# Attention layer on one core: class units with values, register products and register turns moved in the step table

## The chip, the cores and the metric

The kernel runs on one core of a Trainium2 chip. The metric is the device time of one execution in microseconds (us); lower is better. TensorE (PE) multiplies matrices, with its weight loads (PEld) as a separate record. VectorE (DVE) takes maxima and small elementwise work. ScalarE (ACT) computes exponentials and copies. GpSimd (POOL) has some subtractions. SyncE (SP) issues the DMAs. The engines run apart from each other and meet at semaphores.

## The reference

The input x has 8 batches of 256 tokens by 128 features, and every attention has 16 heads of 8 features. Three residual stages follow one another: causal self attention with low-rank weight additions, cross attention within a window of 64 tokens to either side, and the class attention:

```
qkv = (x @ W_qkv).reshape(Bx, Nx, 3, H, D)
sim = (qg_n[None, None] * q_n).sum(-1).mean(-1)      # tokens after the first 5
sim = (sim - sim.min()) / (sim.max() - sim.min())
pos = sim > 0.9
x_pos = masked_attn(pos)      # keys: the 5 register tokens and those in pos
x_neg = masked_attn(~pos)     # keys: the 5 register tokens and the others
reg_out = (x_pos[:, :REG] + x_neg[:, :REG]) * 0.5
tok_out = jnp.where(pos[:, :, None, None], x_pos[:, REG:], x_neg[:, REG:])
out = jnp.concatenate([reg_out, tok_out], axis=1).reshape(Bx, Nx, Cx)
return out @ W_proj + b_proj
```

So a token of the class attention sees the keys of its own class. The 5 register tokens need two attentions, whose mean is taken. The change concerns only the order of work in this third stage.

## The kernel before

The work is cut into units: one batch of one stage. A unit has two halves of 8 heads, and a half is one slot g of a software pipeline with 8 steps, p = 0 to 7. Even slots are the first half of a unit, odd slots the second. PE, ACT and DVE each walk over the same slots and steps in the same order, which is written out by hand, and wait for one another by semaphores.

In a class slot every step has a **pair** (`both_passes`): two matmuls of the second pass of head c of this half (L592, into one of two banks of `ps_b`) and two of the first pass of a head two slots ahead (L598, into one of three banks of `ps_a`), interleaved. ACT takes the exponential of `ps_b` (L924, into a ring of 12 buffers). DVE takes the row maximum of `ps_a` (L989). Pair c waits for exponential c-2 and for the maximum three chunks back. Step 7 has a ninth chunk of the first pass, for the register queries (L653).

Around the pairs lie tasks, each at the step that the table `PLACES` gives, one table for the even and one for the odd slots of a kind of unit:

- `values_a`, `values_b`: attention values of heads 0 to 3 of this half, and of heads 4 to 7 of the half before (L674, 16 small products). `copy_out` is ACT's copy of both (L930).
- `max_rows`: the split maxima (POOL, L381 and L382) of the next half are turned on PE (L701), copied by ACT (L862), stored, and loaded into the stacks by SP (L475, L483, L487).
- `reg_scores` (L780, exponential L904), `reg_values` (L790, copy L908), `reg_turn` (L797, then DVE L1091 and L1092): the register tokens' second attention. `reg_turn` belongs to the half before.
- `values` (L753, copy L896): value projection of the next unit.
- `turn_out` (L761, DVE L1066 to L1076), `turn_heads` (L767, copy L901), `project` (L771, DVE L1084): the way out of a unit.

All of these except the values passes and `copy_out` share two PSUM banks ("bench"). The k-th task of the whole program takes bank k mod 2 and waits until task k-2 was taken out of it (semaphores `cleared`). On each engine a step has first its pair, exponential or maxima, then `values_b` and `values_a` (PE) or `copy_out` (ACT), then the bench tasks in the fixed order of `bench_tasks`. DVE copies the register queries of the next but one half (L1106) at step 1, after that step's maximum. There are 8 class units. Seven have pairs in all 16 steps, and the last has second passes alone.

Of the kernel before, what the change touches and what calls it, by code (L numbers as in the profile page):

```python
# [24 lines left out]
def layer_kernel(nc: bass.Bass, x, ctx_1024, L0_attn_wq, L0_attn_aq, L0_attn_bq, L0_attn_wk, L0_attn_ak,  # L25
# [38 lines left out]
    def live(u):  # L64
# [13 lines left out]
             reg_scores=2, reg_turn=0, reg_values=6, stats3=7, copy_out=3, values_b=0, values_a=7),  # L78
        dict(max_rows=0, turn_x3=3, qk3=5, part2=4, part3=4, q_tokens=5, turn_out=5, values=7, reg_scores=5,
             reg_turn=4, reg_values=7, scale3=1, stats=3, scale=7, copy_out=2, values_b=0, values_a=7)),  # L80
        CROSS: (
        dict(max_rows=0, turn_x=1, turn_ctx=1, qk=5, part2=7, part3=7, turn_out=4, turn_heads=6, project=7,
             reg_scores=2, reg_turn=0, reg_values=6, stats3=7, copy_out=2, values_b=1, values_a=7),
        dict(max_rows=1, turn_x3=4, qk3=6, part2=7, part3=7, q_tokens=6, turn_out=7, values=7, reg_scores=5,
             reg_turn=4, reg_values=7, scale3=1, stats=3, scale=7, copy_out=3, values_b=2, values_a=7)),
        CLASS: (
        dict(max_rows=0, turn_x=1, turn_ctx=1, qk=3, part2=5, part3=5, turn_out=4, turn_heads=6, project=7,
             reg_scores=3, reg_turn=2, reg_values=5, stats3=7, copy_out=1, values_b=0, values_a=7),
        dict(max_rows=1, turn_x3=3, qk3=5, part2=6, part3=5, q_tokens=5, turn_out=7, values=5, reg_scores=4,
             reg_turn=3, reg_values=6, scale3=1, stats=4, scale=7, copy_out=2, values_b=2, values_a=7)),  # L90
    }

    def places(g):
# [1257 lines left out]
```

## Time and profile before

| what | us |
|---|---|
| median of 3 runs (500.99 to 509.66) | 508.39 |
| the profiled execution, its own time | 504.97 |
| its span, first to last instruction | 503.2 |
| PE busy / DVE busy / ACT busy / POOL busy | 419.7 / 360.0 / 288.8 / 163.3 |
| mean granted clock of PE, share of full speed | 0.934 |

The difference of own time and span is launch and end. The class stage is the last part of the span, from about 345 us. Busy times are over the whole span and say nothing of which engine ends a wait in this stage; that is read from the stage's own rows.

### The profile page before, as it was taken

Reading aid. Unit: us, or ns where it says so; the run is one execution under the profiler, and the core shown is the slowest. Engines: PE = TensorE matmul, PEld = TensorE weight load, DVE = VectorE, ACT = ScalarE, POOL = GpSimd, SP = SyncE. Lnnn points to the kernel's source line nnn. Section 1 sums busy time; section 2 is a strip of 40 time slices with the busy share of each in tenths; the row PEclk is TensorE's granted clock in tenths of the full one; section 3 lists DMA queues with packets and bytes.
Section 4 is the critical chain, followed back from the end, with each engine's and each line's share of the span. In section 5 each row is a group of like instructions: output and inputs, shape, how many; then the busy total and the mean of one; then the engine's idle time right before and its main releaser. Section 6 shows DMA issues by size and latency. Waiting matters only on the chain.

```text
span 503.2 us, 13282 instructions
## 1 busy us (share of the span) xinstructions
PE 419.7 (83%) x4724; PEld 264.2 (52%) x4738; DVE 360.0 (72%) x934; ACT 288.8 (57%) x667; POOL 163.3 (32%) x302
## 2 busy tenths in 40 slices
PE   4468989798998998899899987643798998899886
PEld 3246666566666666567667665321244444444442
DVE  4276768587766786978988974635888869888922
ACT  2216666676676575676576656620266757676763
POOL 4902334643333354645646555410000000000000
PEclk9998999999999999999999999855588879999989
DMA  4454745542543343544555522470211311221000
GB/s 109 107 124 110 158 96 140 120 92 74 129 99 79 87 101 82 136 106 121 136 130 129 129 68 66 107 145 6 69 38 37 81 47 40 80 61 36 17 14 12
DMA packets 63156, 44.28 MB, mean 88 GB/s; under 512 B 10034, under 2 KB 61556, under 8 KB 61556
## 3 DMA queue, kind: packets, MB, share of 16 engines
q1 hardware_dynamic: 62564, 43.21, 35.7%
q8 instruction: 39, 0.64, 0.6%
q10 hardware_dynamic: 528, 0.22, 0.2%
q14 instruction: 25, 0.20, 0.1%
HBM read 22.62 MB, written 20.53 MB: 86 GB/s over the span
## 4 chain that ended last, share of the span: by engine, by line
PE 48%; DVE 16%; DMA 15%; issue 9%; ACT 6%; SPq 4%; POOL 3%; ACTq 0%; POOLq 0%; DVEq 0%
PE ps_v L674 11%; DMA stk<-part_scr 10%; DVE nm L989 7%; PE ps_b L592 6%; PE ps_a L629 4%; PE ps_b L584 4%; DMA max_scr<-mt 3%; PE bench L761 2%; PE bench L736 2%; PE ps_a L643 2%; SPq L503 2%; ACT pr L924 2%; PE bench L771 2%; PE bench L737 2%; PE bench L753 2%
## 5 line engine op out<-in xcount | busy, mean ns | idle before, releaser
L989 DVE TENSOR_REDUCE nm<-ps_a 128x2 f32<-128x512 f32 (+2 forms) x368 | 218.1, 627 | 50.3 <-PE ps_a L629 39.8
L924 ACT ACTIVATE pr<-ps_b 128x384 f32<-128x384 f32 (+1 forms) x384 | 196.2, 530 | 75.4 <-PE ps_b L584 39.4
L674 PE MATMUL ps_v<-pr,vv 128*32 128x256 f32 (+2 forms) x1536 | 92.7, 361 | 2.8 <-POOL pr L1211 2.0
L584 PE MATMUL ps_b<-stk 99*128 99x192 bf16 (+2 forms) x512 | 84.5, 248 | 6.1 <-ACT pr L924 3.9
L629 PE MATMUL ps_a<-stk 96*128 96x192 bf16 (+2 forms) x512 | 80.8, 250 | 6.3 <-DMA stk<-part_scr 5.7
L1211 POOL TENSOR_SCALAR_AFFINE_SELECT pr<-pr 128x256 f32<-128x256 f32 (+1 forms) x128 | 63.7, 530 | 43.2 <-ACT pr L924 43.2
L1205 POOL TENSOR_SCALAR_AFFINE_SELECT pr<-pr 128x1024 f32<-128x1024 f32 x32 | 35.2, 1101 | 77.5 <-ACT pr L924 77.5
L674 PEld LDWEIGHTS ps_v<-pr,vv 128*32 128x32 f32 x1536 | 41.8, 112 | 33.0 <-issue 13.8
L598 PE MATMUL ps_a<-stc 50*128 50x256 bf16 x256 | 51.7, 306 | 5.5 <-DMA stc<-cls_t 3.4
L629 PEld LDWEIGHTS ps_a<-stk 96*128 96x128 bf16 x512 | 48.7, 100 | 14.4 <-issue 0.8
L592 PE MATMUL ps_b<-stc 53*128 53x256 bf16 x256 | 50.0, 291 | 7.0 <-ACT pr L924 6.1
L584 PEld LDWEIGHTS ps_b<-stk 99*128 99x128 bf16 x512 | 42.7, 98 | 22.5 <-ACT pr L924 10.3
L643 PE MATMUL ps_a<-mask_w,identb 128*128 128x384 bf16 x128 | 42.0, 328 | 10.0 <-DMA stk<-part_scr 8.6
L381 POOL TENSOR_TENSOR nm<-nm 128x17 f32<-128x17 f32 x16 | 3.5, 219 | 137.3 <-DVE nm L989 137.3
L862 ACT ACTIVATE mt<-bench 48x128 bf16<-48x128 bf16 (+1 forms) x48 | 13.0, 270 | 38.9 <-PE bench L701 38.3
L761 PE MATMUL bench<-ident,ot 128*128 128x128 f32 x192 | 30.8, 284 | 4.4 <-DVE hx L1092 2.8
L930 ACT ACTIVATE ot<-ps_v 128x512 f32<-128x512 f32 x48 | 28.7, 597 | 7.2 <-PE ps_v L674 7.2
L592 PEld LDWEIGHTS ps_b<-stc 53*128 53x128 bf16 x256 | 15.7, 97 | 25.9 <-ACT pr L924 15.5
L761 PEld LDWEIGHTS bench<-ident,ot 128*128 128x128 f32 x192 | 20.8, 142 | 13.6 <-issue 6.2
L1227 POOL TENSOR_TENSOR rs<-ve,neg_half 128x2 f32<-128x2 f32 x24 | 16.9, 705 | 33.6 <-DVE ve L1014 23.8
L1041 DVE TENSOR_TENSOR rest<-bench,parts 128x512 f32<-128x512 f32 x16 | 11.0, 689 | 20.7 <-ACT parts L886 20.7
L896 ACT ACTIVATE vv<-bench 128x256 f32<-128x256 f32 x24 | 9.2, 384 | 27.8 <-PE bench L753 27.4
(156 smaller groups left out, 564.3 us busy)
## 6 DMA issues: line engine op xcount, KB each, us to landing
stk<-part_scr SPq DMA_DIRECT2D x32, 384.0 KB, 4.5
part_scr<-parts SPq DMA_DIRECT2D x48, 192.0 KB, 3.1
part_scr<-parts SPq DMA_DIRECT2D x48, 128.0 KB, 2.2
stc<-part_scr SPq DMA_DIRECT2D x32, 192.0 KB
part_scr<-parts SPq DMA_DIRECT2D x48, 64.0 KB, 1.9
stk<-max_scr SPq DMA_DIRECT2D x64, 6.0 KB
ct<-in_ctx_dram SPq DMA_DIRECT2D x8, 128.0 KB, 3.1
out_dram<-xr SPq DMA_DIRECT2D x8, 128.0 KB, 1.9
```

The source lines that it names most:

```text
L584: last = pe.matmul(ps_b[:, i % 2, at:at + b - a], stk[0:KB, buf, h, 1, t * P:(t + 1) * P], stk[0:KB, buf, h, 0, a:b], start=True, stop=True)
L592: return pe.matmul(ps_b[:, i % 2, S * t:S * (t + 1)], stc[r:r + KX, buf, h, 1, t * P:(t + 1) * P], stc[r:r + KX, buf, h, 0, :], start=True ...
L598: return pe.matmul(ps_a[:, no % 3, S * t:S * (t + 1)], stc[r:r + KC, buf, h, 0, t * P:(t + 1) * P], stc[r:r + KC, buf, h, 1, :], start=Tru ...
L629: return pe.matmul(dst, stk[0:KA, buf, h, 0, t * P:(t + 1) * P], stk[0:KA, buf, h, 1, a:b], start=start, stop=True, skip_group_check=True)
L643: pe.matmul(bank[:, 0:2 * WW], identb[:, :], mask_w[:, :, :].rearrange("p a b -> p (a b)"), start=True, stop=False, skip_group_check=True)
L674: last = pe.matmul(ps_v[32 * j:32 * j + 32, quad, a:b], vv[:, buf, t, h, :], pr[:, (i + j) % RING, at:at + b - a], start=(t == 0), stop=Tr ...
L761: last = pe.transpose(bench[:, GV * i:GV * (i + 1)], ot[:, g % 2, q, P * t:P * (t + 1)], ident[:, :])
L924: act.activation(pr[:, i % RING, 0:wd], ps_b[:, i % 2, 0:wd], ACT.Exp, scale=SCALE).then_inc(exp_done, 1)
L930: act.activation(ot[:, g % 2, :, :], ps_v[:, :, :], ACT.Copy).then_inc(ot_ready, 1)
L989: dve.tensor_reduce(dst, src, AX.X, ALU.max, negate=True).then_inc(max_taken, 1)
L1205: pool.affine_select(out=both, in_=both, compare_op=ALU.is_ge, fill=0.0, base=0, pattern=[[0, 4], [0, 2], [1, P]], channel_multiplier=-1). ...
L1211: last = pool.affine_select(out=v, in_=v, compare_op=ALU.is_ge, fill=0.0, base=base, pattern=[[0, 4], [s, m]], channel_multiplier=-s)
```

## The change

Six entries of the table for class units get another step. Nothing is added or removed in what is computed.

- even slots: `reg_turn` 2 to 0, `reg_values` 5 to 4;
- odd slots: `values` 5 to 4, `reg_turn` 3 to 1, `values_b` 2 to 1.

```diff
--- before.py
+++ after.py
@@ -85,9 +85,9 @@
              reg_turn=4, reg_values=7, scale3=1, stats=3, scale=7, copy_out=3, values_b=2, values_a=7)),
         CLASS: (
         dict(max_rows=0, turn_x=1, turn_ctx=1, qk=3, part2=5, part3=5, turn_out=4, turn_heads=6, project=7,
-             reg_scores=3, reg_turn=2, reg_values=5, stats3=7, copy_out=1, values_b=0, values_a=7),
-        dict(max_rows=1, turn_x3=3, qk3=5, part2=6, part3=5, q_tokens=5, turn_out=7, values=5, reg_scores=4,
-             reg_turn=3, reg_values=6, scale3=1, stats=4, scale=7, copy_out=2, values_b=2, values_a=7)),
+             reg_scores=3, reg_turn=0, reg_values=4, stats3=7, copy_out=1, values_b=0, values_a=7),
+        dict(max_rows=1, turn_x3=3, qk3=5, part2=6, part3=5, q_tokens=5, turn_out=7, values=4, reg_scores=4,
+             reg_turn=1, reg_values=6, scale3=1, stats=4, scale=7, copy_out=2, values_b=1, values_a=7)),
     }
```

On PE, in an odd slot, steps 1 to 3 (L592 and L598 twice each are a pair, L674 `values_b`, L701 `max_rows`, L797 `reg_turn`), what was there and what is there now:

```order
+L674 MATMUL ps_v<-pr,vv 32x256 x8
 L701 MATMUL bench<-identb,nm 51x128
-L592 MATMUL ps_b<-stc 128x256
-L598 MATMUL ps_a<-stc 128x256
-L592 MATMUL ps_b<-stc 128x256
-L598 MATMUL ps_a<-stc 128x256
-L674 MATMUL ps_v<-pr,vv 32x256 x8
-L592 MATMUL ps_b<-stc 128x256
-L598 MATMUL ps_a<-stc 128x256
-L592 MATMUL ps_b<-stc 128x256
-L598 MATMUL ps_a<-stc 128x256
 L797 MATMUL bench<-ident,otx 8x128 x2
```

`values_b`, `max_rows` and `reg_turn` now follow one another without a pair between them. The two pairs that stood there follow `reg_turn`.

On ACT, in the same odd slot, from the copy of the maxima rows (L862) on. L924 are exponentials, L930 `copy_out`, L904 and L908 the register steps, L896 the copy of the values. Before:

```order
L862 ACTIVATE mt<-bench 51x128
L924 ACTIVATE pr<-ps_b 128x512
L930 ACTIVATE ot<-ps_v 128x512
L924 ACTIVATE pr<-ps_b 128x512 x2
L904 ACTIVATE px<-bench 128x128
L924 ACTIVATE pr<-ps_b 128x512
L896 ACTIVATE vv<-bench 128x32x8
L924 ACTIVATE pr<-ps_b 128x512
L908 ACTIVATE otx<-bench 128x16
```

And now:

```order
L862 ACTIVATE mt<-bench 51x128
L924 ACTIVATE pr<-ps_b 128x512
L930 ACTIVATE ot<-ps_v 128x512
L924 ACTIVATE pr<-ps_b 128x512 x2
L904 ACTIVATE px<-bench 128x128
L896 ACTIVATE vv<-bench 128x32x8
L924 ACTIVATE pr<-ps_b 128x512 x2
L908 ACTIVATE otx<-bench 128x16
```

The copy of the values now stands ahead of exponential 5, which stood ahead of it.

On DVE, in an even slot (L1106 the register queries of step 1, L1091 and L1092 `reg_turn`, L1066 to L1076 `turn_out`). Before:

```order
L1106 COPY qxf<-stc 48x4x5 x2
L1106 COPY qxs<-stc 48x4x5 x2
L989 TENSOR_REDUCE nm<-ps_a 128x2
L1091 RECIPROCAL recx<-bench 8x8
L1092 SCALAR_TENSOR_TENSOR hx<-bench,recx 8x64
L989 TENSOR_REDUCE nm<-ps_a 128x2 x2
L1066 RECIPROCAL rec<-bench 128x16
```

And now:

```order
L1091 RECIPROCAL recx<-bench 8x8
L1092 SCALAR_TENSOR_TENSOR hx<-bench,recx 8x64
L989 TENSOR_REDUCE nm<-ps_a 128x2
L1106 COPY qxf<-stc 48x4x5 x2
L1106 COPY qxs<-stc 48x4x5 x2
L989 TENSOR_REDUCE nm<-ps_a 128x2 x3
L1066 RECIPROCAL rec<-bench 128x16
```

The register turn now comes ahead of maximum 1 and of the queries. Between the queries and `turn_out` there are three maxima and nothing else. The orders of POOL and of SP are the same as before.

## Rows read from the trace of the kernel before

**Rows 1.** Busy time in stretches of one unit each: us, PE, PEld, DVE, ACT, POOL, PEclk, DMA share, GB/s.

```profile
441.97:458.25 16.28, 14.67 (x241) 7.48 (x242) 14.37 (x38) 11.33 (x27) 0.87 (x4) 1.00 0.25 64
...
389.58:409.31 19.73, 18.75 (x243) 8.80 (x242) 14.85 (x38) 11.80 (x27) 0.87 (x4) 0.75 0.20 53
```

**Rows 2.** Timeline of PE, even slot: start, us, line, op, tile [idle before, releaser].

```profile
446.62 0.28 PE L592 MATMUL ps_b<-stc 53*128 53x256 bf16 x1
...
446.94 1.07 PE L674 MATMUL ps_v<-pr,vv 128*32 128x256 f32 x16
447.94 0.24 PE L701 MATMUL bench<-identb,nm 128*51 128x128 bf16 x1
448.12 0.28 PE L592 MATMUL ps_b<-stc 53*128 53x256 bf16 x1
...
448.35 0.27 PE L592 MATMUL ps_b<-stc 53*128 53x256 bf16 x1
...
448.66 0.38 PE L797 MATMUL bench<-ident,otx 128*8 128x128 f32 x2
449.20 0.28 PE L592 MATMUL ps_b<-stc 53*128 53x256 bf16 x1 [0.15 <-ACT pr L924]
...
449.52 0.36 PE L780 MATMUL bench<-qxs,stc 117*128 117x16 bf16 x8
450.17 0.28 PE L592 MATMUL ps_b<-stc 53*128 53x256 bf16 x1 [0.30 <-ACT pr L924]
...
451.03 0.65 PE L761 MATMUL bench<-ident,ot 128*128 128x128 f32 x4 [0.47 <-DVE hx L1092]
...
451.94 0.44 PE L790 MATMUL bench<-px,vv 128*32 128x8 f32 x32
452.31 0.28 PE L592 MATMUL ps_b<-stc 53*128 53x256 bf16 x1
...
453.06 0.41 PE L767 MATMUL bench<-ident,heads 128*128 128x128 f32 x2 [0.35 <-DVE heads L1076]
```

**Rows 3.** Timeline of PE, odd slots.

```profile
442.85 0.28 PE L592 MATMUL ps_b<-stc 53*128 53x256 bf16 x1
...
443.28 0.71 PE L753 MATMUL bench<-w,xt 128*128 128x128 f32 x4
...
456.00 0.24 PE L701 MATMUL bench<-identb,nm 128*51 128x128 bf16 x1
456.53 0.28 PE L592 MATMUL ps_b<-stc 53*128 53x256 bf16 x1 [0.30 <-ACT pr L924]
```

**Rows 4.** Timeline of ACT, the even slot.

```profile
447.05 0.60 ACT L924 ACTIVATE pr<-ps_b 128x512 f32<-128x512 f32 x1 [1.40 <-PE ps_b L592]
...
449.04 0.59 ACT L930 ACTIVATE ot<-ps_v 128x512 f32<-128x512 f32 x1
449.51 1.09 ACT L924 ACTIVATE pr<-ps_b 128x512 f32<-128x512 f32 x2
450.47 0.31 ACT L904 ACTIVATE px<-bench 128x128 f32<-128x128 f32 x1
```

**Rows 5.** Timeline of DVE, the even slot.

```profile
448.58 0.69 DVE L989 TENSOR_REDUCE nm<-ps_a 128x2 f32<-128x512 f32 x1 [0.42 <-PE ps_a L598]
...
450.55 0.18 DVE L1091 RECIPROCAL recx<-bench 8x8 f32<-8x8 f32 x1
...
450.91 1.27 DVE L989 TENSOR_REDUCE nm<-ps_a 128x2 f32<-128x512 f32 x2
452.10 0.23 DVE L1066 RECIPROCAL rec<-bench 128x16 f32<-128x16 f32 x1
```

**Rows 6.** Timeline of SP, the last load of maxima rows in an odd slot.

```profile
442.82 0.60 SPq L487 DMA_DIRECT2D qxs<-max_scr  x2
```

**Rows 7.** Busy time in stretches of 4 us, columns as in Rows 1.

```profile
396.00:400.00 4.00, 3.08 (x66) 1.61 (x60) 3.67 (x12) 3.17 (x8) 0.00 (x0) 0.95 0.09 16
...
416.00:420.00 4.00, 3.08 (x66) 1.58 (x62) 3.85 (x12) 3.22 (x8) 0.00 (x0) 1.00 0.12 19
```

## The prediction

> **What bounds the kernel now.** The page gives PE 83% of the span and DVE 72%, but as averages over three stages. The change touches only the third, so I read that stage unit by unit. The busy times of one unit come first [rows 1]. With the clock at full speed (1.00, the level of 2.4 GHz) a unit takes 16.28 us, of which PE works 14.67 and DVE 14.37. PE idles 1.61 us, DVE 1.91, and neither can be left alone. ACT works 11.33. Even if every wait of PE went, a unit could only become 14.67 long. That is the ceiling of any reordering: 7 full units by 1.61 is 11.3 us.
>
> Then I read the timelines of the three engines in the even slot [rows 2, 4, 5] and of PE in the odd one [rows 3]. A reader should see who holds PE. I count from start to start, which makes each wait some 0.08 longer than the bracket, since the tail of the matmul before is in it. In the even slot pair 3 waits 0.23 (448.66 + 0.31 to 449.20) and pair 4 waits 0.34, both for an exponential. `turn_out` waits 0.54 for the bank that DVE's register turn empties, and `turn_heads` 0.43 (452.31 + 0.32 to 453.06) for the heads from DVE. In the odd slot pair 2 waits 0.35 (456.00 + 0.18 to 456.53) and `values` 0.12 (442.85 + 0.31 to 443.28). Sum 2.01 a unit.
>
> Rows also give the price of a pair. With a task behind it, it takes 0.32 (446.62 to 446.94). With another pair behind it, it takes 0.23 (448.12 to 448.35) [rows 2]. So a run of pairs saves 0.09 for each task that no longer cuts it.
>
> **The change, PE's own work.** No instruction is added or removed. In an odd slot the pairs stood in seven runs: 0-1, 2, 3, 4, 5, 6, 7. Now they are four: 0-1, 2-3-4, 5-6, 7. In an even slot there were seven: 0, 1-2, 3, 4, 5, 6, 7. Now there are five: 0, 1-2-3, 4, 5-6, 7. That is 5 x 0.09 = 0.45 less work in each unit. The Trainium skill, TensorEngine Tiling (Array Packing), Key Properties, states a mechanism for this: changing the tiling mode drains TensorE. The 0.23 against 0.32 agrees with it. By that rule alone each unit would keep the whole 0.45.
>
> **The waits, odd slot.** I walk on from pair 0 at 0 with these spacings: `values_b` 1.00, `max_rows` 0.18, `reg_turn` 0.31, `reg_scores` 0.31, `values` 0.65 (0.71 less its tail), `reg_values` 0.37. An exponential starts 0.43 after its pair (446.62 to 447.05), frees its bank 0.63 after its start, and lets the next ACT instruction start after 0.48 [rows 2 to 4]. `values_b` starts at 0.55 and needs no new exponential, so pair 2's wait of 0.35 goes. Pair 2 starts at 2.04 and pair 3 at 2.27. Pair 4 needs exponential 2, which starts at 2.47 and is done at 3.10, so it waits 0.60. That is the price of the gathering: for 1.5 us ACT got nothing, and then three pairs come at once for two banks. `reg_turn` is now early, so the 0.12 of `values` goes. On ACT the copies for the register scores (0.16) and for the values (0.32) now both stand ahead of exponential 5, which starts at 4.88. Pair 7 waits for it until 5.51, 0.21 of wait. The slot ends at 7.51, against 7.45 now. Work fell by 0.28 and waits rose by 0.34.
>
> **The waits, even slot.** Time 0 is pair 0 again. DVE ends maximum 0 at 1.54 (448.58 less 0.42) and stood idle 0.42 until pair 1 gave maximum 1 [rows 5]. Now `reg_turn` (0.31 on PE) stands ahead of pair 1, which starts at 1.81 instead of 1.50. DVE uses the hole for the register turn (0.36, 450.55 to 450.91), which stood in its busiest stretch. So DVE gains 0.36 and loses 0.31, about nothing. `turn_out`'s wait of 0.54 for DVE goes. But pair 3 now waits 0.60 for exponential 1 and pair 4 waits 0.33 for exponential 2, as `copy_out` (0.47, 449.04 to 449.51) stands between them. `reg_values` in step 4 waits 0.35 for the register exponential of step 3 (0.31 long, [rows 4]), where a whole pair and `turn_out` used to cover it. `turn_out`, queued behind, is ready for DVE 0.11 after its three maxima (0.61 each). `turn_heads` still waits for the heads, now 0.51. Sum of waits 1.79 against 1.54, and work is 0.18 less. Net +0.08.
>
> **What is moved past what.** `reg_turn` in the even slot takes the bank of `turn_out` of the slot before. DVE has emptied it 0.6 before PE comes there, so that wait costs nothing. If DVE were later it would cost up to the 0.31 of that task. In the odd slot `max_rows` comes 0.43 later (behind `values_b`, less one pair's start and wait), and with it SP's store and loads. The last load was issued until 443.42 [rows 6], and its rows are needed at pair 0 at 446.62 [rows 2], 3.2 later. The slack covers 0.43 if a load lands in under 2.8. No row shows the landing itself. If it doesn't, at most the 0.43 is paid each unit, and nothing can be gained there. I take 0, since the rows show no wait of this pair for a DMA.
>
> **The sum.** A unit at full clock: -0.46 work, +0.59 waits, so +0.14. Six such units make +0.8. One of the seven ran at a mean clock of 0.75 and took 19.73 with only 0.98 of idle [rows 1]. There PE is the bound, waits are mostly covered, and 0.45 is saved, call it -0.5. The last unit has second passes alone. ACT bounds it, and I take 0 (bounds -0.7, pair 2's wait gone twice, and +0.7). Together +0.3 on the profiled execution's 504.97, so 505.3. That execution lies 3.4 below the median of 508.39. The four times shown have a mean of 506.0 and run from 500.99 to 509.66. I forecast 506.5.
>
> **Rivals.**
> - *The starts stay saved.* If the pairs of a run find ACT ready, because exponentials start sooner than I place them, the waits stay at 2.01 and the 0.45 is kept, over 7 units 3.2 us, giving 503. For it: the drain rule above. Against: exponential 2 can't start before pair 2, and that is the whole wait.
> - *ACT becomes the bound (slower).* Its place is the gap from exponential 1 to exponential 2 in both slots. If pairs in a run are no shorter after `reg_turn`, and each wait of 0.60, 0.33 and 0.35 adds in full while DVE's lost 0.31 comes back as a wait of `turn_heads`, a unit pays 0.6 more: +4.2, giving 510.5. It decides when DVE starts `turn_out` of the even slot later than about 6.0 after pair 0 (5.48 now, 452.10 less 446.62, and 5.57 by my walk).
> - *The clock.* In the 4 us to 400 PE was busy 3.08 and its clock began to fall (0.95). The rest of that unit ran slow, at the level of 1.2 GHz in part. In the 4 us to 420, with the same 3.08, nothing fell [rows 7]. One such fall cost 19.73 - 16.28 = 3.45 us [rows 1]. Both lie at the even slot's waits. The change puts 1.8 of waits there instead of 1.5. Three more falls in seven units would cost 10.3 and be slower by 2%: 517. All falls gone would give 3 to 7 back: 500. The Trainium skill, TensorE: Matmul & The Clock Gate, Part 1, has the clock follow how busy PE has lately been. Rows with equal busy time and different outcomes agree only in part.
> - *It does not do what it says.* `reg_turn` could stand waiting at its new place, for its bank. With the margin of 0.6 I give this 1 in 50, at +1.5: 508.
>
> **Chances.** Forecast 0.60, starts saved 0.13, ACT bound 0.12, more falls of the clock 0.08, fewer 0.05, bank 0.02. The range of 500 to 512.5 leaves out the worst clock case and the edges of the others, about 0.2, and has the spread of the runs in it. Two per cent, about what a measurement of this kernel can tell from no change, is 10 us: faster means under 498.2, slower over 518.6. Waits alone can't reach either. The clock can, and bigger savings if the walk missed a wait that goes. I give 0.07, 0.83 and 0.10.
>
> **What would show it.** In a unit's PE timeline: pair 4 of the odd slot and pair 3 of the even slot wait about 0.5 each for L924. L753 and L761 no longer wait for L1092. L790 of the even slot waits about 0.3 for L904. PE's busy time in a unit falls by 0.4 or so and the unit stays within 0.3 of 16.28. DVE's idle time ahead of L1066 in the even slot is short. The forecast is wrong if a unit at full clock is under 15.9 or over 16.8, if L592 waits for a DMA, or if the number of slow stretches changes.

## The result and the profile after

The changed kernel took 513.33 us (median of 6 executions, 510.39 to 523.58), the kernel before 508.37 (500.99 to 513.21). The ratio is 1.0135, 95% interval 1.0085 to 1.0184. By the ratio it is slower by 6.9 us, less than 2%, and its median is outside the forecast range of 500 to 512.5. Unless said otherwise a ratio compares only the fast executions of a kernel, those within 1.5% of its fastest one. The medians are 5.0 us apart. Run again, the ratio was 1.0171 (1.0105 to 1.0238). The table shows five changed entries, not the six named with the change.

Busy times of the changed kernel in stretches of one class unit, from `project` to `project` (us, PE, PEld, DVE, ACT, POOL, PEclk, DMA share, GB/s):

```profile
392.36:408.93 16.57, 14.34 (x244) 7.61 (x241) 14.47 (x38) 11.21 (x26) 0.87 (x4) 1.00 0.24 63
408.93:425.50 16.57, 14.34 (x245) 7.61 (x241) 14.56 (x38) 11.21 (x26) 0.87 (x4) 1.00 0.25 63
425.50:444.12 18.62, 16.81 (x244) 8.56 (x240) 14.78 (x38) 11.28 (x26) 1.30 (x6) 0.84 0.23 56
444.12:462.52 18.40, 16.25 (x245) 8.36 (x241) 14.56 (x37) 11.28 (x26) 0.87 (x4) 0.87 0.21 56
462.52:480.41 17.89, 15.66 (x245) 8.24 (x241) 14.32 (x37) 11.21 (x26) 0.44 (x2) 0.92 0.05 13
```

Against [rows 1] a unit at full clock takes 16.57 instead of 16.28. PE works 14.34 instead of 14.67 and idles 2.23 instead of 1.61. So PE's work became less, as forecast for gathered pairs, and the waits took more than that. Three of these five units ran partly at the lower level of the clock.

The PE timeline of the even slot answers [rows 2]:

```profile
417.09 0.28 PE L592 MATMUL ps_b<-stc 53*128 53x256 bf16 x1
...
417.41 1.07 PE L674 MATMUL ps_v<-pr,vv 128*32 128x256 f32 x16
418.41 0.24 PE L701 MATMUL bench<-identb,nm 128*51 128x128 bf16 x1
418.58 0.38 PE L797 MATMUL bench<-ident,otx 128*8 128x128 f32 x2
418.90 0.28 PE L592 MATMUL ps_b<-stc 53*128 53x256 bf16 x1
...
419.98 0.28 PE L592 MATMUL ps_b<-stc 53*128 53x256 bf16 x1 [0.47 <-ACT pr L924]
...
420.95 0.28 PE L592 MATMUL ps_b<-stc 53*128 53x256 bf16 x1 [0.29 <-ACT pr L924]
...
421.70 0.44 PE L790 MATMUL bench<-px,vv 128*32 128x8 f32 x32 [0.36 <-ACT px L904]
422.07 0.66 PE L761 MATMUL bench<-ident,ot 128*128 128x128 f32 x4
...
423.75 0.41 PE L767 MATMUL bench<-ident,heads 128*128 128x128 f32 x2 [0.47 <-DVE heads L1076]
```

`values_b`, `max_rows` and `reg_turn` stand together. L761 no longer waits for L1092. In its place `reg_values` (L790) waits 0.36 for the register exponential (L904), and `turn_out` stands behind it. DVE then takes up `turn_out` (L1066) 5.67 us after pair 0, against 5.48 before [rows 5]:

```profile
422.76 0.26 DVE L1066 RECIPROCAL rec<-bench 128x16 f32<-128x16 f32 x1 [0.16 <-PE bench L761]
```

In the odd slot the forecast wait of pair 4 is there too:

```profile
411.84 0.27 PE L592 MATMUL ps_b<-stc 53*128 53x256 bf16 x1
...
412.68 0.28 PE L592 MATMUL ps_b<-stc 53*128 53x256 bf16 x1 [0.47 <-ACT pr L924]
```

Where the clock fell shows in the stretches of 4 us, in the columns of [rows 7]:

```profile
432.00:436.00 4.00, 4.00 (x57) 1.91 (x55) 2.90 (x10) 1.65 (x6) 0.44 (x2) 1.00 0.52 133
436.00:440.00 4.00, 2.88 (x56) 1.89 (x56) 3.13 (x10) 2.80 (x7) 0.00 (x0) 0.77 0.13 25
440.00:444.00 4.00, 3.95 (x34) 1.46 (x30) 2.95 (x7) 2.06 (x4) 0.43 (x2) 0.50 0.35 90
```

In the stretch with the even slot's waits PE is busy 2.88 of 4 us. The clock falls within it (0.77) and is at 0.50 in the next. In the kernel before, the two stretches at these waits had 3.08, one with a fall and one without [rows 7].

### The profile page after: what moved, and what is told of

Its sections match the earlier page's. It is cut to its first block, busy times and chain, and to the rows that moved or that the text cites. A ratio compares the mean times of both kernels' runs of the same rounds, so it can differ in the third digit from the quotient of the medians.

```text
span 514.6 us, 13282 instructions
## 1 busy us (share of the span) xinstructions
PE 424.3 (82%) x4724; PEld 269.9 (52%) x4738; DVE 360.5 (70%) x934; ACT 287.3 (56%) x667; POOL 162.9 (32%) x302
## 4 chain that ended last, share of the span: by engine, by line
PE 44%; DMA 18%; DVE 13%; ACT 10%; issue 9%; SPq 4%; POOL 3%; ACTq 0%; POOLq 0%; DVEq 0%
DMA stk<-part_scr 12%; PE ps_v L674 10%; DMA max_scr<-mt 5%; DVE nm L989 4%; ACT pr L924 4%; PE ps_a L629 4%; PE ps_b L592 4%; PE ps_b L584 3%; PE bench L761 3%; PE bench L736 2%; PE bench L771 2%; PE ps_a L643 2%; ACT ot L930 2%; PE bench L737 2%; POOL pr L1211 2%
## 5 line engine op out<-in xcount | busy, mean ns | idle before, releaser
L924 ACT ACTIVATE pr<-ps_b 128x384 f32<-128x384 f32 (+1 forms) x384 | 195.0, 533 | 85.9 <-PE ps_b L592 42.3
L674 PE MATMUL ps_v<-pr,vv 128*32 128x256 f32 (+2 forms) x1536 | 93.3, 363 | 2.4 <-POOL pr L1211 1.7
L584 PE MATMUL ps_b<-stk 99*128 99x192 bf16 (+2 forms) x512 | 86.1, 252 | 6.3 <-ACT pr L924 3.7
L674 PEld LDWEIGHTS ps_v<-pr,vv 128*32 128x32 f32 x1536 | 41.9, 112 | 32.9 <-issue 15.1
L592 PE MATMUL ps_b<-stc 53*128 53x256 bf16 x256 | 46.8, 293 | 12.2 <-ACT pr L924 11.5
L584 PEld LDWEIGHTS ps_b<-stk 99*128 99x128 bf16 x512 | 43.7, 100 | 23.4 <-ACT pr L924 10.2
L598 PE MATMUL ps_a<-stc 50*128 50x256 bf16 x256 | 49.1, 306 | 4.8 <-DMA stc<-cls_t 3.4
L862 ACT ACTIVATE mt<-bench 48x128 bf16<-48x128 bf16 (+1 forms) x48 | 13.0, 270 | 44.0 <-PE bench L701 43.8
L761 PE MATMUL bench<-ident,ot 128*128 128x128 f32 x192 | 32.1, 292 | 1.4 <-ACT ot L930 1.3
L592 PEld LDWEIGHTS ps_b<-stc 53*128 53x128 bf16 x256 | 16.7, 98 | 31.2 <-ACT pr L924 20.3
L930 ACT ACTIVATE ot<-ps_v 128x512 f32<-128x512 f32 x48 | 28.6, 597 | 3.1 <-PE ps_v L674 3.1
L761 PEld LDWEIGHTS bench<-ident,ot 128*128 128x128 f32 x192 | 21.7, 147 | 9.1 <-issue 5.9
L1066 DVE RECIPROCAL rec<-bench 128x16 f32<-128x16 f32 x48 | 12.1, 252 | 19.0 <-PE bench L761 18.6
```

Source lines behind the costliest of these rows:

```text
L584: last = pe.matmul(ps_b[:, i % 2, at:at + b - a], stk[0:KB, buf, h, 1, t * P:(t + 1) * P], stk[0:KB, buf, h, 0, a:b], start=True, stop=True)
L592: return pe.matmul(ps_b[:, i % 2, S * t:S * (t + 1)], stc[r:r + KX, buf, h, 1, t * P:(t + 1) * P], stc[r:r + KX, buf, h, 0, :], start=True ...
L598: return pe.matmul(ps_a[:, no % 3, S * t:S * (t + 1)], stc[r:r + KC, buf, h, 0, t * P:(t + 1) * P], stc[r:r + KC, buf, h, 1, :], start=Tru ...
L674: last = pe.matmul(ps_v[32 * j:32 * j + 32, quad, a:b], vv[:, buf, t, h, :], pr[:, (i + j) % RING, at:at + b - a], start=(t == 0), stop=Tr ...
L761: last = pe.transpose(bench[:, GV * i:GV * (i + 1)], ot[:, g % 2, q, P * t:P * (t + 1)], ident[:, :])
L924: act.activation(pr[:, i % RING, 0:wd], ps_b[:, i % 2, 0:wd], ACT.Exp, scale=SCALE).then_inc(exp_done, 1)
```

## Theories and how they are told apart

A **fall** is a stretch at the lower level of the clock. I call **half-clock time** of an execution 2 x (1 - mean clock) x span. It is the time at the lower level if all else was at the full one. The means below are over all executions of a kernel but two outliers (clock 0.811, and one of 1217 us). In the kernel before, 109 executions had 69.8 us on average, and each us of it cost 0.35 to 0.42 us of time (fits over four sets of executions). Some 24 to 26 us of it lie in the first class unit and 22 to 44 before it, in all 18 profiles. The **full units** below are those between the first and the sixth `project` of the class stage, five in each profile.

- Theory A: longer waits (0.29 a unit), and beside them more falls of the clock from more idle PE time.
- Theory B: beside the 0.29 a unit all is chance.
- Theory C: the number of falls hangs on the length of a unit.
- Theory D, later E: the falls hang on one place, the wait after pair 4 of the even slot.

## Experiments: both kernels again, and the parts

**b_again**: the kernel before, unchanged.

> The kernel before once more, for a second profile and more executions. A class unit at full clock takes 16.28 us as before. Theory A (the change costs in two parts, 0.29 us in each of seven units by the waits for exponentials, and the rest by longer stretches at the lower clock) and theory B (all of the rest of the 5 us is chance between executions) both expect a ratio of 1.00 here; how far the mean clock differs between executions (0.934 in the first profile) shows what chance alone does.

Ratio 0.9971 (0.9929 to 1.0013), unit 16.28, half-clock time 67 us. One of its units had a fall. Chance moves one execution by several us, but not the ratio.

**a_again**: the changed kernel, unchanged.

> The changed kernel once more. Both theories: 16.57 us for a class unit at full clock. Theory A: ratio 1.01, and a mean clock below that of the kernel before in most executions (0.926 to 0.932 against 0.934 and up). Theory B: ratio about 1.004, which is seven units by 0.29 us alone, and clocks as before.

Ratio 1.0171. Half-clock time 85 us here and 75 in the first six, against 70 of before. Theory B falls. Falls were seen in five units of its profile, as in this one:

```profile
426.28:444.70 18.42, 16.61 (x244) 8.36 (x240) 14.56 (x37) 11.29 (x26) 0.97 (x5) 0.86 0.22 57
```

**odd_only**: even slots as before. Against the changed kernel:

```diff
-             reg_scores=3, reg_turn=0, reg_values=4, ...
+             reg_scores=3, reg_turn=2, reg_values=5, ...
```

> Only the odd slots' part: values 4, reg_turn 1, values_b 1. Walk: the odd slot takes 7.52 instead of 7.45, the even one stays 8.83, a unit 16.35. Theory A: ratio 1.001 to 1.004, since the waits of the even slot, where the clock fell, are as before. If the odd slot's gathering is the dear part: unit above 16.5 and ratio about 1.01.

The unit is 16.35, exactly the walk. The ratio is 1.0119 (1.006 to 1.0177) with half-clock time 76 us over four executions, more than the 1.004 of my expectation. The waits of its even slot are those of the kernel before, so they do not explain the rise.

**even_only**: odd slots as before. Against the kernel before:

```diff
-             reg_scores=3, reg_turn=2, reg_values=5, ...
+             reg_scores=3, reg_turn=0, reg_values=4, ...
```

> Only the even slots' part: reg_turn 0, reg_values 4. The even slot takes 9.05 us instead of 8.83 (what the changed kernel showed), the odd one 7.45: a unit 16.50. Theory A (more falls of the clock because PE idles more in the even slot's waits): falls at least as many as in the changed kernel, ratio 1.01 or more. Theory C (how many falls there are hangs on the length of a unit, not on its idle time): falls too, since the length moved. If falls come by chance: ratio 1.003.

Ratio 1.0334 (1.0284 to 1.0383), the worst of all, with half-clock time 100 us. All five of its full units in the profile had falls:

```profile
390.74:409.30 18.56, 17.05 (x245) 8.55 (x241) 14.79 (x38) 11.38 (x26) 1.30 (x6) 0.84 0.22 56
```

**no_rv**: the changed kernel with `reg_values` of even slots back in step 5.

```diff
-             reg_scores=3, reg_turn=0, reg_values=4, ...
+             reg_scores=3, reg_turn=0, reg_values=5, ...
```

> The changed kernel with reg_values of the even slots back in step 5. By my walk its wait for the register exponential (0.43 us) goes; turn_out of the even slot is ready early again and DVE sets the pace: even slot 8.85, a unit 16.37. Theory A: falls fewer than in the changed kernel, ratio about 1.005. Theory C: as odd_only, whose unit was 16.35: ratio about 1.01.

Ratio 1.0026 (0.999 to 1.0062). One number of the five takes nearly the whole loss away:

```profile
386.14:402.46 16.32, 14.37 (x244) 7.50 (x241) 14.38 (x38) 11.21 (x26) 0.87 (x4) 1.00 0.24 63
```

PE idles 1.95 here, more than the 1.61 of before, and no full unit had a fall. So theory A is wrong as I had put it: the sum of idle time does not decide.

**rv_only**: the kernel before with `reg_values` 4, nothing else.

```diff
-             reg_scores=3, reg_turn=2, reg_values=5, ...
+             reg_scores=3, reg_turn=2, reg_values=4, ...
```

> The kernel before with reg_values of the even slots in step 4 instead of 5, and nothing else. Theory D (this move alone does most of the harm: it puts a wait for the register exponential into the slot's idle stretch): a unit of 16.5 us or more, more stretches at the lower clock, ratio above 1.01. Theory C (length of the unit alone): the ratio follows the unit's length, and if that stays at 16.3 us the ratio is 1.00.

Ratio 1.0264 (1.017 to 1.0359), half-clock time 93 us, from four executions. Over all executions of both kernels the ratio of the means is lower, 1.018. A wait and three units:

```profile
401.78 0.44 PE L790 MATMUL bench<-px,vv 128*32 128x8 f32 x32 [0.47 <-DVE hx L1092]
```

```profile
405.57:421.87 16.30, 14.57 (x244) 7.56 (x240) 14.48 (x38) 11.32 (x26) 0.87 (x4) 1.00 0.25 64
421.87:439.17 17.30, 15.99 (x245) 8.12 (x241) 14.79 (x38) 11.38 (x26) 0.88 (x5) 0.90 0.21 61
439.17:457.38 18.21, 16.90 (x245) 8.37 (x241) 14.56 (x37) 11.39 (x26) 1.29 (x6) 0.85 0.22 57
```

At full clock the unit is 16.30, 0.02 longer than before. Length can't be the cause here, and my expectation of 16.5 or more was wrong. Nearly all of the loss is the clock. The wait is not the one that theory D named either: L790 waits 0.47 for L1092, just as L761 did in its place [rows 2], and not for the register exponential.

**rt_even_only**: the kernel before with `reg_turn` 0 in even slots.

```diff
-             reg_scores=3, reg_turn=2, reg_values=5, ...
+             reg_scores=3, reg_turn=0, reg_values=5, ...
```

> The kernel before with reg_turn of the even slots in step 0 instead of 2, and nothing else. From no_rv (16.31) and odd_only (16.35, of which the odd slot's part is 0.07) a unit should take 16.24 to 16.26 us. Theory D: falls of the clock as before or fewer, ratio 1.00. If this move were the harmful one: ratio above 1.01.

Ratio 1.0035 (0.9983 to 1.0087), unit 16.25. No fall in a full unit, though half-clock time (68 us) is about that of before. In the profile 17 us at the lower clock lay in the last unit.

**rs_early**: the changed kernel with the register exponential ready in time.

```diff
-             reg_scores=3, reg_turn=0, reg_values=4, ...
+             reg_scores=2, reg_turn=0, reg_values=4, ...
```

> The changed kernel with reg_scores of the even slots in step 2 instead of 3, so that the register exponential is ready when reg_values comes in step 4. Walk: no wait of L790 for L904, the even slot 8.85 us, a unit 16.37. Theory D: the loss of the change goes almost wholly, ratio 1.003. If the place of reg_values and not its wait is the cause: unit 16.57 and ratio 1.01 or more.

Ratio 1.0023 (0.9974 to 1.0072), unit 16.31, no falls in full units. `reg_values` still stands in step 4. So the step of `reg_values` alone is not the harm. PE waits 0.59 ahead of pair 4 instead, and L790 follows without a wait:

```profile
403.48 0.28 PE L592 MATMUL ps_b<-stc 53*128 53x256 bf16 x1 [0.59 <-ACT pr L924]
...
403.80 0.44 PE L790 MATMUL bench<-px,vv 128*32 128x8 f32 x32
```

## Experiments: length and idle time alone

These issue some matmuls of a pair once more than needed. The results are the same and no task moves.

**busy**: the changed kernel, pair 3 of odd and pair 2 of even slots twice.

```diff
+                if c == (3 if g % 2 else 2):
+                    class_scores(g, c, 0)
...
                 class_scores(g, c, 0)
```

> The changed kernel with the four matmuls of one pair issued twice, just ahead of the long wait: pair 3 of odd slots and pair 2 of even slots. By my walk both lie in a wait of 0.60 us, so a unit at full clock stays at 16.57 us while PE is busy 0.7 to 0.9 us more in it. Theory A with idle PE as the cause of the falls: fewer stretches at the lower clock, ratio to before about 1.004. If the falls don't hang on PE's idle time in these waits: ratio as for the changed kernel, 1.01.

The unit stayed at 16.57 and PE worked 14.8. Still the ratio was 1.016 (1.0098 to 1.0223). 0.4 us more of PE work did not bring the ratio down. In the even slot it halved the wait of pair 3 (0.47 to 0.25), and the wait of 0.36 ahead of L790 was untouched.

**pad**: the kernel before, six matmuls more in odd slots.

```diff
+                if g % 2 and c == 6:
+                    for t in (0, 1, 0):
+                        class_scores(g, c, t)
+                        class_first(g + 2, i, c2, t)
```

> The kernel before with six matmuls of pair 6 in odd slots issued once more than needed, 0.32 us of PE work that nothing hides and no new wait: a unit 16.6 us with PE busy 15.0. Theory A (idle time in the waits brings the falls): falls as in the kernel before or fewer, ratio 1.004 from seven units by 0.32. Theory C (the length of a unit against the clock's own rhythm): more falls, as in the changed kernel, ratio 1.01.

Ratio 1.0198 (1.0149 to 1.0248), unit 16.62, half-clock time 84 us. A longer unit with no new wait came with more half-clock time, as theory C had it. But its profile has no more of it in the full units (6.8 us) than those of before (10.3 and 3.4). A fall of 17 us lies in the last unit.

**no_rv_pad**: `no_rv` with the same six matmuls.

> The no_rv kernel, which showed no fall of the clock in its full units, with the six redundant matmuls of pad in its odd slots: a unit of about 16.63 us, as long as that of pad, but with the shallower idle stretch of no_rv in its even slots. Theory D (the depth of the idle stretch in the even slot is needed for a fall): no more falls than no_rv, ratio 1.007. Theory C (length alone): falls as in pad, ratio 1.02.

Ratio 0.9997 (0.9948 to 1.0046), no falls in full units. But the unit was 16.40 and not 16.63, since waits absorbed most of the work. So this tells little on length. Half-clock time was 62 us, less than that of before, although the unit is 0.12 longer. **pad_rt** repeats it on `rt_even_only`.

> The rt_even_only kernel, which has no wait after pair 4 of the even slots and showed no fall in its full units, with the six redundant matmuls of pad in its odd slots: a unit of about 16.57 us. Theory E: no falls in the full units, ratio 1.004 from the length alone. Theory C (a longer unit brings falls by itself): as pad, ratio 1.02.

The unit was 16.58, as planned, and none of the five full units had a fall:

```profile
440.45:457.02 16.57, 14.93 (x250) 7.78 (x246) 14.41 (x38) 11.39 (x26) 0.87 (x4) 1.00 0.24 63
...
473.60:491.22 17.62, 16.30 (x231) 7.98 (x227) 8.92 (x25) 11.54 (x26) 0.87 (x4) 0.88 0.05 12
```

The ratio is 1.0092 (1.0025 to 1.0158), below `pad` and above the 1.004 of length alone, which its interval still holds. The clock fell in the last unit (last row), and half-clock time was 74 us.

**rv_busy**: `rv_only` with pair 4 of even slots twice, 0.21 us of work just ahead of the wait.

```diff
+                if g % 2 == 0 and c == 4:
+                    for t in range(2):
+                        class_scores(g, c, t)
+                        class_first(g + 2, i, c2, t)
```

> The rv_only kernel (reg_values of even slots in step 4, unit 16.30 us, ratio 1.026) with pair 4 of the even slots issued twice, 0.21 us of PE work just ahead of the wait of 0.47. Theory E (the idle time at this very place lets the clock fall): the unit stays at 16.3 to 16.4 us, its wait there is 0.26, and the falls go: ratio 1.00 to 1.01. If the falls hang on where reg_values stands and not on idle time: ratio still about 1.025.

Filling this wait takes the falls away. The ratio went from 1.0264 to 1.0006 (0.9962 to 1.0051), over all executions from 1.018 to 0.999, and half-clock time from 93 to 65 us. The unit is unchanged at 16.30:

```profile
416.89 0.44 PE L794 MATMUL bench<-px,vv 128*32 128x8 f32 x32 [0.25 <-DVE hx L1096]
```

```profile
404.38:420.68 16.30, 14.79 (x249) 7.76 (x245) 14.48 (x38) 11.43 (x26) 0.87 (x4) 1.00 0.23 65
...
436.98:453.28 16.30, 14.79 (x249) 7.76 (x245) 14.39 (x38) 11.43 (x26) 0.87 (x4) 1.00 0.26 64
```

**b_busy**: the same four matmuls in the kernel before.

> The kernel before with pair 4 of the even slots issued twice, 0.21 us of PE work in its wait of 0.47 ahead of turn_out. Theory E: a unit of 16.28 us as before and fewer falls than the kernel before itself has in some executions, ratio 0.992 to 1.00. If filling the wait does nothing: 1.00, with as much slow time as before (some 69 us an execution).

Ratio 0.9939 (0.9892 to 0.9986), half-clock time 64 us. By this ratio useless work makes the kernel before 3 us faster. Over all executions the ratio of the means is 0.995, and its resampled interval (0.990 to 1.000) reaches 1. So a slowdown is ruled out, and the gain is likely but not certain.

**a_fill**: the same in the changed kernel.

> The changed kernel, nothing moved back, with pair 4 of the even slots issued twice in the wait of 0.36 us ahead of reg_values. Theory E: the unit stays at 16.57 to 16.6 us, its falls of the clock go, and what is left of the loss is seven units by 0.29 us and the last unit: ratio 1.004 to 1.006, with slow time as in rv_busy (65 us an execution). If the falls of the changed kernel come from its other waits: ratio still 1.013 or more.

Median 510.35 against 508.45 of before on that chip, which is 1.004. There is no interval, as one execution of the kernel before there was 1.5% faster than all the others. Half-clock time was 67 us against 75 and 85 without the filling. The full units stayed at 16.56 with no fall:

```profile
406.74:423.30 16.56, 14.55 (x248) 7.80 (x244) 14.54 (x38) 11.32 (x26) 0.88 (x4) 1.00 0.24 64
```

Taken together: 18 profiles of 16 kernels. In the even slot PE can wait at three places in a row: ahead of pair 3, ahead of pair 4, and ahead of the task behind pair 4. I add up these three waits for the full units.

| sum of the three waits, us | profiles | lower clock in the five full units |
|---|---|---|
| 0.90 to 0.92 | both of before, `busy`, `odd_only`, `rv_only`, `pad` | 3.4 to 13.5 us |
| 1.12 to 1.13 | both of after, `even_only` | 13.6 to 18.7 us |
| 0.70 to 0.77 | `no_rv`, `no_rv_pad`, `rs_early`, `rt_even_only`, `pad_rt`, `rv_busy`, `b_busy`, `a_fill` | none |
| 0.34 to 0.62 | `v2` (below) | none |

The wait behind pair 4 by itself (theory E) does not sort them. `v2` keeps 0.34 to 0.62 of it, unfilled, and had no fall. The sum of the three sorts all 18, but I found it afterwards and no kernel was built to test it. It does not say how much the clock falls: `rv_only` has the same three waits as the kernel before, and 93 us of half-clock time against 70.

## A version that beats both

**v2** moves `values_b` of even slots to 1, and in odd slots `values_b` to 1, `reg_turn` to 2 and `copy_out` to 3, from the table before.

> A version that should beat both: even slots with values_b 1 (maximum 1 reaches DVE 0.4 us sooner); odd slots with values_b 1, reg_turn 2, copy_out 3 (pair 2 no longer waits, and exponential 3 is not behind the copy). Walk: even slot 8.4, odd slot 7.1 to 7.3, a unit 15.5 to 15.7. Seven units give -4 to -5 us: ratio 0.99. Theory A: falls no more than before, as idle PE time is under 1.1 us a unit. Theory C: can't say, as the length moves the other way.

Ratio 0.9904 (0.9867 to 0.994), 498.06 us. The unit is 15.5, DVE idles 1.3 and PE 0.8 of it, and no full unit had a fall. Pairs 3 and 4 no longer wait, but the wait behind pair 4 is still there:

```profile
429.91 0.66 PE L761 MATMUL bench<-ident,ot 128*128 128x128 f32 x4 [0.34 <-DVE hx L1092]
```

```profile
418.25:433.69 15.44, 14.69 (x244) 7.47 (x241) 14.13 (x38) 11.18 (x26) 0.87 (x4) 1.00 0.26 67
433.69:449.14 15.45, 14.68 (x245) 7.44 (x241) 14.13 (x38) 11.18 (x26) 0.87 (x4) 1.00 0.27 67
```

## Why the prediction was wrong, point by point

- **PE's own work.** Forecast -0.46 a unit, measured 14.67 to 14.34, -0.33. Pairs in a run are 0.23 apart, as forecast from [rows 2] (411.61 to 411.84). The sign held, and the size was 0.13 too big, perhaps as I counted tails of matmuls as waits. The drain that the Trainium skill, TensorEngine Tiling (Array Packing), Key Properties, states (a change of mode drains TensorE) fits the saving, but it did not decide the time.
- **Odd slot.** Forecast +0.06, measured +0.07 (`odd_only`). The wait of pair 4 for L924 is where it was placed.
- **Even slot.** Forecast +0.08, measured +0.22 (16.57 less 16.28 and 0.07). The mis-sized term is `reg_values`. I gave its wait 0.35, and 0.36 was measured, but my walk had DVE start `turn_out` at 5.57 after pair 0, and it started at 5.67. `no_rv` shows that on top of the other moves this one is worth 0.26 of the unit (16.57 against 16.31): the delay went through `turn_out`, DVE and `turn_heads` to the slot's end. Without them it is worth 0.02 (`rv_only`).
- **Low-clock unit.** Forecast -0.5. At the same mean clock of 0.84 a unit took 18.62, and 18.39 in the profile of before. Nothing was saved.
- **Last unit.** Forecast 0 within 0.7. From the sixth `project` to the seventh, which holds its even slot, it took 15.30 in `b_again`, 16.09 in `rv_busy` and 16.04 in `rs_early`, all without a fall. So with `reg_values` in step 4 this unit takes 0.7 to 0.8 more. My bound of +0.7 was at its edge.
- **The clock.** This was the step that failed. The sum had no term for falls of the clock. I had them as a rival at 0.08, at the right place, and argued from [rows 7] that equal busy time had given different outcomes. Half-clock time rose from 69.8 to 80.5 us (11 executions), which at 0.38 us each is 4.1 us. The three terms give 7 x 0.29 + 0.8 + 4.1 = 6.9 us, and 6.9 were measured. That they meet so closely is in part luck, since half-clock time is that of both sets of executions, and the second set by itself lost 8.7 us. The rival had its price wrong too. I took 3.45 us for a fall from one that lasted 10.2 us, and all other falls of full units in the 18 profiles lasted 3.4 or 6.8. That waits at this place bring the falls is shown by `rv_only` and `rv_busy`, and for the changed kernel by `no_rv`, `rs_early` and `a_fill`. The Trainium skill, TensorE: Matmul & The Clock Gate, Part 1, has the clock follow recent PE activity. The runs agree with it, but the sum of a unit's idle time was the wrong measure for it (1.95 in `no_rv` without falls, 1.73 in `rv_only` with many).
- **Banks and DMA.** Both costed at nothing, rightly. No L592 row of a full unit waits for a DMA, and L797 for no bank.
- **Base.** 506.5 leaned on four executions, and only 0.3 of it was the change. The executions behind the ratio have a mean of 506.5 for the kernel before, and by them the loss of 6.9 is the whole miss. By the medians the change cost 5.0, and the base was 2 too low.

**Left open.** The three waits of the even slot sort the profiles with falls from those without, but something else sets how often they lead to one. `pad`, `odd_only` and `rv_only` have the same three waits as the kernel before and more half-clock time (84, 76 and 93 us against 70). In `pad` and `odd_only` the unit is longer, in `rv_only` small products follow the wait and the next wait for the heads is 0.47 instead of 0.35. None of these was tested by itself. `pad_rt` may keep some loss that its length does not explain. Why the last unit has between 0 and 19 us at the lower clock in otherwise like kernels was not settled either.

## What to carry to other kernels

Where PE's clock falls in the midst of dense work, look for the waits that lie close together just ahead of the falls and fill or shorten one of them, before counting a unit's idle time. An order of tasks is judged by its dependence chain and by how it groups waits: 0.02 us more in a unit came with 1.8 to 2.6% of the whole (`rv_only`). Read the mean clock of every execution beside its time, since a single profile shows one draw of it.

## What the runs showed of the hardware

- In the nine profiles with falls no wait of PE in a full unit was longer than 0.47 us. In the stretches of 4 us where two of these falls began, PE was busy 3.08 and 2.88.
- A quarter microsecond of redundant matmuls in the last of three neighbouring waits (`rv_busy`, `a_fill`) took the falls of the full units away. 0.4 us at two other places (`busy`), which left 0.90 us of waits there, did not.
- A us at the lower level cost 0.35 to 0.42 us of time. That it is less than 0.5 because waits hide a part is my reading.
- Redundant work did not slow a kernel down and probably made it faster: 0.9939 (0.9892 to 0.9986), over all executions 0.995 (0.990 to 1.000).
